# Decoder layer: routing of half the batches moved amid the last attention rounds, a packed tail tile, and a new order of weight loads

**Profiler page.** One profiled execution on the slowest core, in us unless ns is written; L12 is line 12 of the kernel. 1 busy time (PEld: TensorE's weight loads), 2 busy tenths in 40 slices (PEclk: granted clock), 3 DMA queues, 4 the chain that ended last, 5 costly groups with the idle time before them and its releaser, 6 DMA issues.

```text
span 2188.5 us, 43075 instructions
## 1 busy us (share of the span) xinstructions
PE 1986.4 (91%) x10630; PEld 1048.8 (48%) x10638; DVE 1740.9 (80%) x3313; ACT 1534.4 (70%) x4345; POOL 729.7 (33%) x983
## 2 busy tenths in 40 slices
PE   7889989999999999999999998888819999999994
PEld 3544545322322223222332221113719999999994
DVE  6889885799999999999999999997724555555554
ACT  4655555899999999999999999997302333333333
POOL 0112111244444444444444441100653333333332
PEclk9989989899999999999999999999859999999997
DMA  4111104766758666685766757562682222222224
GB/s 156 44 44 72 58 24 125 199 119 101 130 113 152 114 107 124 112 132 133 109 124 120 125 116 89 118 74 83 193 179 34 36 36 36 36 36 36 36 38 166
DMA packets 126117, 212.39 MB, mean 97 GB/s; under 512 B 31554, under 2 KB 94786, under 8 KB 124882
## 3 DMA queue, kind: packets, MB, share of 16 engines
q1 hardware_dynamic: 98272, 151.74, 38.0%
q0 software_dynamic: 26240, 59.00, 10.4%
q10 hardware_dynamic: 1554, 1.05, 0.2%
HBM read 138.38 MB, written 73.74 MB: 97 GB/s over the span
## 4 chain that ended last, share of the span: by engine, by line
PE 36%; ACT 35%; issue 20%; POOL 3%; DMA 3%; DVE 3%; ACTq 1%; SPq 0%; DVEq 0%; POOLq 0%
ACT w_all L1431 32%; PE psum L1717 12%; PE psum L1727 11%; PE psum L473 7%; POOL list_all L1597 3%; PE psum L520 1%; PE psum L1704 1%; DMA v_all<-w_all 1%; PE psum L692 1%; ACTq L1430 1%; PE psum L500 1%; ACT w_all L822 1%; DMA list_all<-pairs,slot_u 0%; DVE stats L1997 0%; PE psum L534 0%
## 5 line engine op out<-in xcount | busy, mean ns | idle before, releaser
L1431 ACT ACTIVATE w_all<-psum,neg_max 128x512 f32<-128x512 f32 (+1 forms) x1664 | 1109.6, 838 | 9.3 <-DVE neg_max L1335 9.3
L1335 DVE TENSOR_REDUCE neg_max<-psum 128x1 f32<-128x512 f32 (+1 forms) x1664 | 1017.3, 676 | 15.9 <-PE psum L1271 14.1
L1431 ACT ACTIVATION_READ_ACCUMULATOR w_all<-psum,neg_max 128x1 f32 (+1 forms) x1664 | 597.9, 359 | 0.0
L1271 PE MATMUL psum<-qst,kst 96*128 96x512 bf16 (+1 forms) x1664 | 530.0, 388 | 69.7 <-ACT w_all L1431 60.3
L1239 PE MATMUL psum<-w_all 128*32 128x512 f32 (+1 forms) x3328 | 445.8, 609 | 0.1
L1271 PEld LDWEIGHTS psum<-qst,kst 96*128 96x128 bf16 (+1 forms) x1664 | 129.8, 98 | 654.8 <-ACT w_all L1431 633.2
L1771 ACT ACTIVATE hid<-psum,b 128x128 f32<-128x128 f32 x568 | 162.5, 369 | 396.0 <-PE psum L1717 396.0
L1402 POOL TENSOR_TENSOR w_all<-vst,inv 128x64 f32<-128x64 f32 (+1 forms) x416 | 117.1, 291 | 676.6 <-DVE inv L1303 676.1
L1717 PE MATMUL psum<-xst,w 128*128 128x128 f32 x2272 | 266.9, 276 | 0.0
L1717 PEld LDWEIGHTS psum<-xst,w 128*128 128x128 f32 x2272 | 261.1, 193 | 0.1
L1727 PE MATMUL psum<-area,hid 128*128 128x256 f32 x1136 | 256.9, 379 | 0.0
(11 more groups left out here) (210 smaller groups left out, 1856.8 us busy)
## 6 DMA issues: line engine op xcount, KB each, us to landing
kst<-k_parts SPq DMA_DIRECT2D x384, 112.0 KB, 6.4
k_parts<-k_out POOLq DMA_DIRECT2D x52, 336.0 KB, 4.0
w_all<-in_W SPq DMA_DIRECT2D x16, 1024.0 KB, 11.9
area<-in_ctxT SPq DMA_DIRECT2D x16, 896.0 KB, 4.6
vst<-v_all SPq DMA_DIRECT2D x64, 224.0 KB, 9.1
qst<-q_parts SPq DMA_DIRECT2D x192, 64.0 KB, 5.8
v_all<-area POOLq DMA_DIRECT2D x13, 896.0 KB, 4.8
q_parts<-q_out POOLq DMA_DIRECT2D x24, 256.0 KB, 3.0
```

The lines of the kernel that those rows point to most:

```text
L1271: pe.matmul(psum[0:r, 2 * sbuf + i, :], kst[:, h, j, t * P:t * P + r], qst[:, h, j, :], start=True, stop=True).then_inc(scores_ready, 1)
L1335: v.tensor_reduce(neg_max[0:r, sbuf, i:i + 1], psum[0:r, 2 * sbuf + i], AX_X, ALU.min) \
L1431: act.activation(probs_at[pb][0:r, j, :], psum[0:r, 2 * sbuf + i, :], ACT.Exp, bias=neg_max[0:r, sbuf, i:i + 1], scale=-1.0, accum_out=sum ...
```

**Starting point.**

| what | us |
|---|---|
| median of 3 runs | 2189.96 (2188.12 to 2193.28) |
| the profiled execution | 2190.17 |
| its span in the trace | 2188.5 |
| busy: TensorE | 1986.4 (91%) |
| busy: VectorE | 1740.9 (80%) |
| busy: ScalarE | 1534.4 (70%) |
| busy: GpSimd | 729.7 (33%) |
| chain that ended last: exponentials of attention | 32% of the span |
| chain that ended last: GpSimd's scatter to the list | 3% |

**Computes.**

```
x = layernorm(x + attn(x, ...))                          # B=8, L=512, D=256
# cross attention: 16 heads of 16, keys and values from ctx (S=1601);
# the softmax runs over the QUERY axis, separately for each key
sm   = einsum('nlhd,nshd->nlhs', q, k) / sqrt(16)
sm   = softmax(sm, axis=1)                               # over l
attn = einsum('nlhs,nshd->nlhd', sm, v).reshape(N, L, 256)
x = layernorm(x + attn @ Wo + bo)
# experts: 8 of them, hidden size 1024, the best two for each token
logits = x @ Wr + br; weights = softmax over the two largest
out = sum over the chosen e of weights[e] * (relu(x @ W1[e] + b1[e]) @ W2[e] + b2[e])
x = layernorm(x + out)
```

**Change tried.** It has four parts. The tail tile of each group: 64 keys of two heads share the 128 partitions of a bank, and the 65th key of all four heads has one bank, so three banks are made, reduced and exponentiated instead of four; the products of such a tile take eight matmuls instead of four, and its values come in six small transfers in place of a part of one. The last three rounds are written out instead of looped, and steps of routing stand in them at fixed tiles: batches 0 to 3 are normed, turned, scored, ranked and scattered there, batch 4 only normed; batches 5 to 7 stay in the stage behind. In the rounds the rows are scaled by GpSimd, not by ScalarE, and everything goes through one PSUM bank. The slots of a batch come from sums that TensorE accumulates (five matmuls instead of two) in place of four dependent additions on VectorE. And the second weights are loaded two at each routing step, while the first weights of the last three experts, whose room now holds the rows being routed, are loaded at the end of routing.

```diff
+    TAIL = P // 2
+    ODD_AT = (64, 0, 96, 32)
+    assert S_REAL == (ST - 1) * P + TAIL + 1
     UT = SU // P
     UNITS, FIRST_UNITS = 2 * B, 3
+    NORMED_AT = (8, 15, 39, 46, 70)
+    NORMED, PLACED = len(NORMED_AT), len(NORMED_AT) - 1
...
+        LATE_W1 = 3
+        y2 = w1_all[:, E - 3].rearrange("p i (t d) -> p i t d", t=TT)
+        x2t = w1_all[:, E - 2, 0].rearrange("p (c l) -> p c l", c=C)
+        x2 = w1_all[:, E - 1].rearrange("p c (t d) -> p c t d", t=TT)
...
+        def rank_masks(pe, b):
+            pe.wait_ge(mask_ready, b + 1)
+            wait(pe, slots_ready, b)
+            pe.matmul(psum[:, 7, 0:(TT + 1) * E], before[:], mask.rearrange("p t e -> p (t e)"),
+                      start=True, stop=False)
+            for t in range(TT):
+                last = pe.matmul(psum[:, 7, (t + 1) * E:(TT + 1) * E].rearrange("p (t e) -> p t e", e=E), ones[:],
+                                 mask[:, t:t + 1].to_broadcast([P, TT - t, E]), start=False, stop=t == TT - 1)
+            last.then_inc(ranks_ready, 1)
...
+            at = step(v.tensor_tensor(slot_of, slot_at.rearrange("p (o e) -> p o e", o=1).to_broadcast([P, TT, E]),
+                                      psum[:, 7, 0:TT * E].rearrange("p (t e) -> p t e", t=TT), ALU.add))
...
+            step(v.tensor_tensor(slot_at, slot_at, psum[:, 7, TT * E:(TT + 1) * E], ALU.add))
...
+            tail = v_all.rearrange("(b r) g p f -> r g b p f", r=2)[1, g, b] \
+                [:, (ST - 1 - UT) * GH * DH:(ST - UT) * GH * DH].rearrange("p (i s d) -> p s i d", s=2, d=DH)
+            slots = vst[:, h, ST - 1].rearrange("p (i s d) -> p s i d", s=2, d=DH)
+            for s in range(2):
+                sp.dma_start(slots[s * TAIL:(s + 1) * TAIL, s], tail[0:TAIL, s]).then_inc(heads_loaded[h], 16)
+            for j in range(GH):
+                i, s = divmod(j, 2)
+                at = ODD_AT[j]
+                sp.dma_start(vst[at:at + 1, h, ST, j * DH:(j + 1) * DH], tail[TAIL:TAIL + 1, s, i]) \
                     .then_inc(heads_loaded[h], 16)
...
+                with eng.Fori(0, FILLED) as it:
+                        tile_step(tile, it, True, None)
+                for it in range(FILLED, NG // 2):
+                    for tile in range(LAG, N_TILE + LAG):
+                        tile_step(tile, it, False, N_TILE * (it - FILLED) + tile)
+
+            SUM_AT, ADD_AT, STATS_AT, TURN_AT = (0, 1, 3, 4), (1, 4), (2, 5), (13, 15)
+            LN_AT, ROOT_AT, SHIFT_AT, SCALE_AT = 6, 7, 8, 8
+            SCORE_AT, PAIR_AT, GAP_AT = 17, 18, 20
+            MASK_AT, RANK_AT, SCATTER_AT = (19, 20), (26, 22), (27, 28)
+            LOAD_AT, STORE_AT = 5, 11
...
+            def batches_at(g):
+
+                return [(b, g - first) for b, first in enumerate(NORMED_AT)]
...
+                load_route(sp, 0)
+                sp.dma_start(xwo, a["xWo"].rearrange("(c p) d -> p c d", p=P)).then_inc(xwo_loaded, 16)
+                load_route(sp, 1)
+                refill(B - 2, 0, 1, False)
+                stored = [FILLED, FILLED]
+                for g in range(LAG, LAST_STEPS + LAG):
+                    half, at = divmod(g - (ST + LAG - 1), ST)
+                    if half >= 0 and at == 0:
+                        it, h = FILLED + half // 2, half % 2
+                        half_round(it // 2, it % 2, h, False)
+                        stored[h] += 1
+                    route_step(g, stored)
                 for h in range(2):
...
                     for j in range(GH):
-                        last = pe.matmul(psum[j * PAD:(j + 1) * PAD, 6, :], v_scaled[0:r, pb, j, :],
-                                         probs_at[pb][0:r, j, :], start=t == 0, stop=t == ST - 1)
+                        out_rows = psum[j * PAD:(j + 1) * PAD, 6, :]
+                        if t < ST - 1:
+                            last = pe.matmul(out_rows, v_scaled[:, pb, j, :], probs_at[pb][:, j, :], start=t == 0,
+                                             stop=False)
+                        else:
+                            pe.matmul(out_rows, v_scaled[:, V_TAIL, j, :], probs_at[pb][:, j // 2, :], start=False,
+                                      stop=False)
+                    if t == ST - 1:
+                        for j in range(GH):
+                            last = pe.matmul(psum[j * PAD:(j + 1) * PAD, 6, :], v_scaled[:, V_ODD, j, :],
+                                             probs_at[pb][:, 2, :], start=False, stop=True)
                     last.then_inc(pv_done, 1)
 
...
+                    if t == ST - 1 and sub == 0:
+                        for i in range(2):
+                            pe.wait_ge(exp_done, head_free(k, i, it))
+                            for s in range(2):
+                                last = pe.matmul(psum[s * TAIL:(s + 1) * TAIL, 2 * sbuf + i, :],
+                                                 kst[:, h, 2 * i + s, t * P:t * P + TAIL], qst[:, h, 2 * i + s, :],
+                                                 start=True, stop=True)
+                            last.then_inc(scores_ready, 1)
+                        return
+                    if t == ST - 1:
+                        pe.wait_ge(exp_done, head_free(k, 1, it))
+                        for j in range(GH):
+                            last = pe.matmul(psum[ODD_AT[j]:ODD_AT[j] + PAD, 2 * sbuf, :],
+                                             kst[:, h, j, t * P + TAIL:t * P + TAIL + PAD], qst[:, h, j, :],
+                                             start=True, stop=True)
+                        last.then_inc(scores_ready, 2)
+                        return
                     for i in range(2):
...
+                def route_step(g):
+                    for b, at in batches_at(g):
+                        if at in SUM_AT:
+                            sum_rows(b, SUM_AT.index(at))
+                        if b < PLACED:
+                            if at in TURN_AT:
+                                turn_rows(b, TURN_AT.index(at))
+                            if at == SCORE_AT:
+                                score_experts(b)
+                            if at == RANK_AT[b % 2]:
+                                if b % 2 == 0:
+                                    pe.wait_ge(logits_ready, b + 2)
+                                rank_masks(pe, b)
+
...
+                    if g is not None:
+                        route_step(g)
...
+                def route_step(g):
+                    for b, at in batches_at(g):
+                        if at in ADD_AT:
+                            add_rows(b, ADD_AT.index(at))
+                        if at in STATS_AT:
+                            row_stats(b, STATS_AT.index(at))
+                            if at == STATS_AT[1]:
+                                wait(v, x2_ready, b)
+                                gather_stats(v, b)
+                        if at == SHIFT_AT:
+                            shift_rows(v, b)
+                        if b < PLACED:
+                            if at == SCORE_AT:
+                                pick_two(v, b, 7)
+                            if at == PAIR_AT:
+                                pair_of(v, b)
+                            if at == MASK_AT[b % 2]:
+                                mask_of(v, b)
+                            if at == RANK_AT[b % 2]:
+                                slots(v, b)
+
+                def tile_step(tile, it, fill, g):
...
+                            if tile % ST == ST - 1 and sub == 1:
+                                v.wait_ge(scores_ready, 2 * (N_SUB * it + k) + 2)
+                                v.tensor_reduce(neg_max[:, sbuf, 0:1], psum[:, 2 * sbuf], AX_X, ALU.min) \
+                                    .then_inc(max_ready, 2)
...
+                def route_step(g):
+                    for b, at in batches_at(g):
+                        if at == SCALE_AT:
+                            scale_rows(b, (0, 1))
+                        if at == SCALE_AT + 1:
+                            scale_rows(b, (2, 3))
+                        if b < PLACED and 0 <= at - SCATTER_AT[b % 2] < 2 * TT:
...
+                def route_step(g):
+                    for b, at in batches_at(g):
+                        if at == LN_AT:
+                            root_of(act, b)
+                        if at == ROOT_AT:
+                            inverse_root(act, b)
+                        if b < PLACED:
+                            if at in TURN_AT:
+                                copy_turned(b, TURN_AT.index(at))
+                            if at == GAP_AT:
+                                exp_gap(act, b)
...
+                    first = W2_EARLY + 2 * (c - NORMED)
+                    for e in range(first, min(first + 2, E)):
+                        load_w2(sp, e)
+                    sp.wait_ge(x2_ready, c + 1)
+                    store_rows(sp, c)
...
-                for e in range(W2_EARLY, E):
```

(149 more changed lines are left out.)

432 lines of the change are left out of this document (236 added, 196 removed).

**Estimate beforehand.** Attention, filled by ScalarE and VectorE, and the 127 us behind it, filled by GpSimd's 64 scatters, were taken to set the time. 2190 - 55 (stage behind) - 12 (tail) + 20 (last rounds) = 2143 us, range 2120 to 2170.

**Effect.** Faster: a run takes 1.1% less time than it did.

The changed kernel takes 2165.32 us (median of 7 runs, 2163.6 to 2170.37) beside 2189.41 us for the kernel before (8 runs). The ratio is 0.9893 with a 95% interval of 0.9882 to 0.9904: 24 us faster. The profiled execution took 2157.87 us (span 2155.7), 7.5 us less than the median of the others, so its stages add up to more gain than the median shows.

The account below looks back on a forecast made before the run.

Parts of the forecast that it names:

- The scatters: Behind attention: batch 4's slots about 16 us after it, then 32 scatters in 41 us; stage from 127 to about 70 us.
- What follows the last scatter: Between the last scatter and the experts: 10 to 15 us for list and gather, where 21 us passed before.
- the late first weights: Behind attention: late first weights share the list and gather time with the other loads and should end near it.
- The tail: Filled rounds: one exponential of 0.66 us fewer in 26 tails could save 17 us; TensorE nearly full, so minus 12.
- The last three rounds: Routing of four and a half batches costs VectorE 28 us, about 15 free, plus stalls, minus 4 for tails: plus 20.
- The way to a slower kernel: Routing steps make TensorE's and VectorE's in-order queues wait: rounds 70 us longer, experts 20 us later, 2205 us; slower 0.05.

**Why the prediction was right in direction, and which sizes it missed.**

The prediction was 2143 us with a range of 2120 to 2170; the kernel took 2165.3, faster as forecast, inside the range, but with 24 us gained of 47. The main cause of the gain is the one it named: half of GpSimd's 64 scatters no longer stand behind attention. That stage shrank from 127.1 to 77.8 us; with only two batches routed amid the rounds instead of four it was 101.6 us and the kernel 10.5 us slower.

- The scatters. It said that batch 4's slots come 16 us after attention and that 32 scatters take 41 us. They began at 15.5 us and took 40.7 us, where 64 had taken 81.9. (With its other term this makes 67 to 72 us for the stage and so 55 to 60 saved; it took 55.)

- What follows the last scatter. The prediction had read that 21 us passed here before, and put 10 to 15 us for list and gather after the change, with no reason given. This term was mis-sized: 21.6 us measured, 21.3 before. With it the stage would have been forecast at 78 us, which it is. It also said that the late first weights share that time with other loads, at no cost of their own. They cost 7.3 us: without them the kernel took 2158.0 us, and 15.3 us passed behind the last scatter. The weights themselves landed in time, at 1599.8, as forecast; but the list, issued behind them on the same queue, landed 6.0 us after its issue instead of 1.7, just behind the 1 MB of biases that stood between, and the scatters' completion came 2 us later.

- The tail. The 12 us to be saved in the filled rounds, argued from ScalarE's 0.66 us for each exponential and capped because TensorE is nearly full, was the term missed most in proportion: 2.7 us measured. With the tail tile of before put back alone the kernel took 2171.5 us, 6 us more than with the packed one. The exponentials are saved: 24 fewer in 24 half-rounds, 15.8 us. But ScalarE's pauses between exponentials, counted over the 0.66 us of an undisturbed start-to-start, grew from 4.7 to 18.2 us. About half of the growth is at the tail of each round's second group, where the scores of the four 65th keys waited until ScalarE had freed two banks although they use one; VectorE's maximum then came 0.65 us late, and ScalarE started twice after 0.98 and 1.04 us instead of 0.66. The first group's tail has no such pause. With these scores made one exponential earlier the pauses fell to 13.1 us and a half-round took 34.41 us instead of 34.57 (34.68 before). The other half is pauses of 0.2 to 0.3 us at three other tiles of the second group; what they come from was not separated.

- The last three rounds. The 20 us forecast came out at +20.9 in the trace of the changed kernel and +23.5 in two kernels that differ from it elsewhere (226.4 us beside 202.9). The size was right, but partly by luck: the forecast's own terms, 28 us of VectorE's time less 4 for the tails and less the 15 it took to be free, give 9, and the other 11 were for stalls that no row had sized. ScalarE's pauses add up to 24.7 us there and 0.7 before; six exponentials fewer take 4.0 off. Only 5.9 us of the pauses hold a step of routing of ScalarE's own; most of the others end with one of VectorE's maxima. Doubling VectorE's row statistics, 7.2 us more work for it, made these rounds 7.9 us longer in the trace; the kernel's median was 3.5 us higher, within overlapping intervals. But the cost does not go by batches, as the forecast's 6 us for each had it: with two batches fewer the rounds were only 3 to 6 us shorter. One fixed part is the load of the next heads' values, which comes behind 2 MB of rows for the routing: ScalarE paused for 2.1 us more than usual in the changed kernel's trace and for 4 to 6 us in five others. With the heads loaded first the projection of batch 0 waited 14.2 us instead and the kernel took 2174.9 us. How the other 17 of the 24.7 us divide between VectorE's load and waits at fixed places is open.

- The way to a slower kernel, in-order queues that wait at the steps put among the tiles, is what that one run showed in small: one step placed ahead of its data waited 14 us, and the kernel took 10 us longer than the changed one. In the change itself no single such wait of ScalarE in the trace was over 2.1 us, and none over 6.3 in the kernels that share its order of loads. (The 2205 us given for that way do not follow from its terms: 2143 with 50 more in the rounds and 20 more behind them is 2213.)

The stage behind the last scatter and the tail were both forecast too favourably, nothing cancelled that, and the result came near the end of the range. The profiled execution (2157.9 us) lies below the median because two of its stages were short. With 226.4 us for the last rounds, as in two other kernels, and 80 for the stage behind (77.0 to 80.3 in four that have the same code there) the three differences are -2.7, +23.5 and -47 us: an estimate of 26 us gained, where the medians have 24.

**What to carry to other kernels.**

Work moved from an idle stage into a full one pays by the difference: here 49 us were saved behind attention and 21 were paid in it, since the engine that received the work had 8 us of 180 to spare. A step written at a fixed place into an in-order queue needs its data there at the latest; look at what the transfer queue has to deliver just before, and do not cure one late load by putting it ahead of another that is wanted as soon. Where several engines pass a few buffers round, dropping an operation from the busiest one gains little if the others then come late: here 15.8 us of exponentials went and 13.5 us of pauses came. And a small load that everything waits for is late by all the bulk that was issued ahead of it on its queue.

**What was not expected of the hardware.**

- A list of 1 KB pieces took 6.0 us to land when 4 MB of weights and biases had been issued on the same queue 10 us before, and 1.7 us with the 3 MB of weights left out. In six kernels it landed 0.17 to 0.19 us after the last bulk load issued ahead of it.
- From the end of the last of 32 indirect scatters, one every 1.27 us, 6.5 us passed until their completion let the next step go when the weights were left out, and 8.6 us with them; in the kernel before, with 64 scatters and more weights under way, it was 10.9 us.
- Kernels with the same work ahead of attention reached its first output copy at times from 443.1 to 450.1 us. This spread of 7 us is more than the packed tail's 2.7 us in the filled rounds or the 3.5 us of the doubled statistics.
